# Twelve short items of unread products on TensorE, in the last turn of a four-layer attention kernel

## The chip, the cores and the metric

The kernel runs on one core of one Trainium2 chip. The metric is the device time of one execution in microseconds: the median of three runs, and beside it one profiled execution, of which every row below is taken. The engines are TensorE (PE; its weight loads are PEld), VectorE (DVE), ScalarE (ACT), GpSimd (POOL) and the DMA queue of SyncE (SP).

## The reference

Sixteen sequences x of 256 x 128 pass through four layers that attend to a context of 64 x 128 per sequence:

- layer 0: RMS norm, 16 heads of width 64, softmax, output product, x added
- layer 1: 16 heads of width 8 with biases and a causal mask, x added, layer norm, a GELU feed-forward part of width 512, added to the normed value
- layer 2: one head of width 128 (softmax of q k^T), x added
- layer 3: 16 heads of width 8 with a key mask, an output product, x added, layer norm, a ReLU feed-forward part of width 512, layer norm again

All of it is f32. The result is the output of layer 3, 16 x 256 x 128.

## The kernel before, in words

Two sequences (g = 0, 1) make one turn, so there are eight turns (t = 0 to 7). Each turn is cut into named items: "front" items (layer 0 and the attention of layer 1) and "back" items (the feed-forward part of layer 1, layers 2 and 3). `ORDER` holds, for each engine, the order of the items written out by hand, for three sections: "first", "loop" (seven passes) and "last". A pass of the loop weaves the back of one turn with the front of the next. The section "last" has only the back of turn 7, with nothing woven in; a name ending in "-" belongs to the turn before, one in "+" to the next. `sections` runs each engine through its list, so every engine has one fixed queue, and semaphores alone tie the queues together.

TensorE's results go to PSUM in bursts. There are five regions: three "big" ones of 1024 f32 columns and two "small" ones of 512. `bursts` lists the bursts of a section in TensorE's order (an item in `ROOMY` takes a big region in place of a small one), and `place` deals the regions out in rotation, big and small each by itself, starting again at number 0 with each section. It also counts for each region how often it is written and drained. A burst is opened with `open_` (TensorE waits until the region's earlier bursts are all drained), and its last product increments `written`; the engine that reads the region increments `drained`. `ready` makes TensorE wait until a burst is drained, for items that need what was copied out of it.

The items that the prediction speaks of, in TensorE's order of the last section (the number behind the underscore is g; lines are those of the profile):

- y1T (transposes, L1023): layer 1's normed value; y1T_0 is at the end of the last pass of the loop, in small region 0. ScalarE copies it rounded to y_hi (L620), VectorE takes the rest, y_lo = value - y_hi (L858), and that read is the one that drains the region. y1T_1 has a big region.
- h1 (L1165, 24 products of 256 columns for both g): up-projection as three products of high and low parts. It waits for y_lo. ScalarE applies GELU (L597). f1 (L1305): down-projection. VectorE adds the bias and y (L869) to get x2.
- x2T (L1023), s2 (L1313, L1317), p2T (L1324), o2 (L1331): layer 2. ScalarE copies x2T (L550), with the closing layer norm of the turn before, norm4- (L614), between its two copies; VectorE takes the row maxima, ScalarE the exponentials.
- q3T (L1023), s3 (L1234: 4 products of a mask, one for each of four row groups; L1238: 16 products on 32 rows each), max3 (L1158), st3 (L1252, L1256, L1260): layer 3's scores twice, once for the row maxima (VectorE, L783, two reductions for each g) and once transposed for the exponentials (ScalarE, L586). s3 and st3 take two big regions each.
- pv3 (L1271), at3 (L1280), a3T (L1023), w3 (L1031): values, attention, output product.
- y3T (L1023), which waits for the layer norm (VectorE's statistics, a power on GpSimd, L504, and ScalarE's norm, L614), then h3 (L1165) and f3 (L1305), built as h1 and f1. Behind f3 come the last layer norm and the store, without TensorE.

`ident_bf` is a 128x128 identity in bf16, `causal` the causal mask in bf16, [128, 2, 64]; both are used in every turn by layer 1's scores. The item that waits on a region looks like this (L1010 ff.):

```python
def open_(key):
    b = burst(*key)
    pe.wait_ge(drained[b.region], b.is_free())
    return psum[b.region], written[b.region]
```

Of the kernel before, what the change touches and what calls it, by code (L numbers as in the profile page):

```python
# [21 lines left out]
KL = 64  # L22
# [4 lines left out]
P = 128  # L27
# [13 lines left out]
BANKS_SMALL, SMALL = 2, 512  # L41
# [18 lines left out]
def each(name, ring):  # L60

    return {"%s_%d" % (name, g): [(name, g, 0, ring)] for g in SEQS}


def each_tiles(name, ring):
    return {"%s_%d" % (name, g): [(name, g, t, ring) for t in TS] for g in SEQS}


def both_halves(name, ring):

    return {"%s_%d" % (name, g): [(name, g, half, ring) for half in range(2)] for g in SEQS}


FRONT = {
    "ctxT": [("ctxT", 0, 0, "small")], "fold_k_0": [("fold_k", 0, 0, "big")], "fold_k_1": [("fold_k", 0, 1, "big")],
    "ctx1": [("ctx_k1", 0, 0, "small"), ("ctx_v1", 0, 0, "small")],
    **each("xnT", "small"), **each("fold_v", "big"),
    **each_tiles("s0", "big"), **each("max0", "small"), **each_tiles("sub0", "more s0"), **each_tiles("p0T", "big"),
    **each("o0", "small"), **each("x1T", "small"), **each("q1", "small"), **both_halves("s1", "big"),
    **each("max1", "small"), **both_halves("st1", "big"), **each("pv1", "small"), **each("at1", "small"),  # L80
    "ctx3": [("ctx_k3", 0, 0, "small"), ("ctx_v3", 0, 0, "small")],
}
BACK = {
    **each("y1T", "small"), **each("h1", "big"), **each("f1", "small"), **each("x2T", "small"), **each("s2", "small"),
    **each("p2T", "small"), **each("o2", "big"), **each("q3T", "small"), **both_halves("s3", "big"), **each("max3", "small"),
    **both_halves("st3", "big"), **each("pv3", "small"), **each("at3", "small"), **each("a3T", "small"), **each("w3", "small"),
    **each("y3T", "small"), **each("h3", "big"), **each("f3", "small"),
}

WEIGHTS = {  # L90
    "wvT": [("wvT", 0, 0, "big")], "wvo_0": [("wvo", 0, 0, "big")], "wvo_1": [("wvo", 0, 1, "big")],
    "l1_wT": [("l1_wT", 0, 0, "big")], "l12_w": [("l12_w", 0, 0, "big")], "l3_small_t": [("l3_small_t", 0, 0, "small")],
    "l3_b": [("l3_b", 0, 0, "small")], "l3_rep": [("l3_rep", 0, 0, "small")], "l3_full": [("l3_full", 0, 0, "small")],
}
# [27 lines left out]
    },  # L122
    "last": {
# [13 lines left out]
}  # L137

FRONT_ITEMS = {*FRONT, *WEIGHTS, "squares", "bias_sums", "xn", "sums0_0", "sums0_1", "mask", "key_blocks1", "key_blocks3",
               "stats1", "norm1", "st1_00", "st1_01", "st1_10", "st1_11"}
# [7 lines left out]
def items(section, turn, engine):  # L150

    for word in ORDER[section][engine].split():
        name = word.rstrip("+-")
        t = turn + (section == "loop" and name in FRONT_ITEMS) + word.count("+") - word.count("-")
        if 0 <= t < TURNS:
            yield name, t


def bursts(section, turn):

    return [(name, g, part, t, "big" if s in ROOMY[section] and ring == "small" else ring)
            for s, t in items(section, turn, "tensor") for name, g, part, ring in {**WEIGHTS, **FRONT, **BACK}[s]]


class Burst:
# [16 lines left out]
def place(at, order, writes, drains):  # L182


    used = {"big": 0, "small": 0}
    for name, g, part, t, ring in order:
        if ring.startswith("more"):
            first = at[(ring.split()[1], g, part, t)]
            region, before = first.region, first.drains
        else:  # L190
            count = BANKS_BIG if ring == "big" else BANKS_SMALL
            region = (ring, used[ring] % count)
            used[ring] += 1
            before = drains[region]
            drains[region] += 1
        writes[region] += 1
        at[(name, g, part, t)] = Burst(region, writes[region], before)


def build(nc, I, out):  # L200
# [3 lines left out]
    with ctx:  # L204
        def sb(name, shape, dt=f32):
            return ctx.enter_context(nc.sbuf_tensor(name, shape, dt))
# [11 lines left out]

        writes, drains, at = {r: 0 for r in regions}, {r: 0 for r in regions}, {}
        place(at, PROLOGUE, writes, drains)  # L220
        for section, turn in passes():
            place(at, bursts(section, turn), writes, drains)
# [9 lines left out]
        def of_each(name, stage):  # L232
# [7 lines left out]
        wo0, wkT, wqT, wvT = (early[:, n * HEADS * DKV:(n + 1) * HEADS * DKV].rearrange("p (c n) -> p c n", n=D)  # L240
                              for n in range(3, 7))
# [41 lines left out]
        ident_bf = sb("ident_bf", [P, P], bf16)  # L283
# [5 lines left out]
        causal = sb("causal", [P, 2, KL], bf16)  # L289
# [677 lines left out]
        def _(pe):  # L967
            mm = nc.tensor.matmul

            def open_pro(key):  # L970
                b = at[key + (0,)]
                if b.drains:
                    pe.wait_ge(drained[b.region], b.is_free())
                return psum[b.region], written[b.region]
# [19 lines left out]
            for part in range(2):  # L994
                ps, full = open_pro(("wqk", 0, part))
# [10 lines left out]
            def stages(turn):  # L1006
                def burst(*key):
                    return at[key + (turn,)]
# [6 lines that stand above are left out]
                def ready(key):  # L1015
                    b = burst(*key)
                    pe.wait_ge(drained[b.region], b.is_drained())
# [27 lines left out]
                def fold_values_weights(part):  # L1045
                    ready(("wvT", 0, 0))
                    ps, full = open_(("wvo", 0, part))
                    r = slice(part * DKV, (part + 1) * DKV)
                    for c in range(PAIRS):
                        last = mm(ps[:, c * D:(c + 1) * D], wvT[r, c, :], wo0[r, c, :], start=True, stop=True)  # L1050
                    last.then_inc(full, 1)
# [54 lines left out]
                def context3():  # L1106
# [12 lines left out]
                                      wv2T[:, :], start=True, stop=True)  # L1119
                    last.then_inc(full, 1)  # L1120

                def context_T():
                    pe.wait_ge(c_loaded, 32 * (turn + 1))
                    ps, full = open_(("ctxT", 0, 0))
                    nc.tensor.transpose(ps[:, 0:P], c_in[:, :], ident[:, :]).then_inc(full, 1)
# [209 lines left out]
                def input_T(g):  # L1335
                    pe.wait_ge(xn_ready, turn * G + g + 1)
                    transpose_tiles(("xnT", g, 0), lambda t: xn[:, g, t, :])

                named = {"wvT": values_weights_T, "wvo_0": lambda: fold_values_weights(0), "wvo_1": lambda: fold_values_weights(1),
                         "l1_wT": l1_weights_T, "l12_w": l12_weights, "l3_small_t": l3_small_T, "l3_b": l3_wq_wk,  # L1340
                         "l3_rep": l3_repeat_columns, "l3_full": l3_repeat_rows,
                         "ctx3": context3, "ctxT": context_T,
                         "fold_k_0": lambda: keys0(0), "fold_k_1": lambda: keys0(1), "ctx1": context1,
                         **of_each("fold_v", values0), **of_each("xnT", input_T),
# [18 lines left out]
                return named  # L1363

            sections("tensor", stages)


# [23 lines left out]
```

## Time and profile before

| what | value |
|---|---|
| median of 3 runs | 656.07 us (656.01 to 657.92) |
| the profiled execution's own time | 656.31 us |
| its span, first to last instruction | 654.5 us |
| mean granted TensorE clock | 0.973 |
| busy share of the span: PE, PEld, DVE, ACT, POOL | 91%, 72%, 62%, 55%, 27% |
| chain that ended last, share on PE | 84% |

A time of the trace is in us from the start of the span. In the summary of 40 slices one slice is 16.4 us. A row of the timeline merges equal instructions that follow each other: start, duration from the first start to the last end, engine, line, operation, output<-inputs, size, count, and in brackets the idle time ahead of it and what ended it. Matmuls are pipelined: the next one starts before the record of the one before has ended.

### The profile page before, as it was taken

What the parts mean: (1) busy time and instruction counts of PE and PEld (TensorE: products, weight loads), DVE (VectorE), ACT (ScalarE), POOL (GpSimd) and SP (SyncE); (2) the same over time, 40 slices, a digit from 0 to 9 for tenths busy, and PEclk for the clock granted to TensorE, in tenths of its full rate; (3) what the DMA queues carried; (4) which work ended last, traced back from release to release, by engine and by line L of the source; (5) the groups of instructions that cost most, each with busy time, mean ns of one, the idle gap of its engine ahead of it and who ended that gap; (6) DMA issues with size and microseconds to landing.
All of it is one profiled execution on the core that took longest, in us unless ns stands there. A gap on an engine that the chain in (4) does not pass through costs nothing.

```text
span 654.5 us, 13834 instructions
## 1 busy us (share of the span) xinstructions
PE 597.4 (91%) x5474; PEld 474.3 (72%) x5474; DVE 404.1 (62%) x1023; ACT 357.1 (55%) x720; POOL 178.4 (27%) x182
## 2 busy tenths in 40 slices
PE   3898899999999999999999999999999999997853
PEld 3766686779686887779686977778686977676543
DVE  2494567476866677476856677586756676562421
ACT  2543366366636667366736666376636665467232
POOL 4030114023150405123241406023331407023032
PEclk9999899999999999999999999999999999999577
DMA  7400000000000000100010000100010000000000
GB/s 219 80 1 18 2 9 1 18 3 1 2 25 18 1 2 1 41 3 1 1 41 3 1 2 1 43 1 1 2 42 3 1 2 12 7 2 2 1 17 16
DMA packets 18624, 10.48 MB, mean 16 GB/s; under 512 B 3328, under 2 KB 17920, under 8 KB 18560
## 3 DMA queue, kind: packets, MB, share of 16 engines
q1 hardware_dynamic: 18560, 9.58, 5.4%
q8 instruction: 45, 0.74, 0.5%
q14 instruction: 19, 0.16, 0.1%
HBM read 7.48 MB, written 2.10 MB: 15 GB/s over the span
## 4 chain that ended last, share of the span: by engine, by line
PE 84%; DVE 5%; ACT 5%; issue 2%; POOL 1%; DMA 1%; POOLq 0%; DVEq 0%; SPq 0%; ACTq 0%
PE ps_big L1165 14%; PE ps_small L1206 8%; PE ps_small L1305 6%; PE ps_big L1238 5%; PE ps_big L1256 5%; PE ps_big L1149 4%; PE ps_big L1197 4%; PE ps_big L1132 4%; PE ps_small L1023 4%; PE ps_big L1305 3%; PE ps_big L1271 3%; PE ps_big L1185 2%; PE ps_small L1271 2%; PE ps_small L1214 1%; ACT probT L586 1%
## 5 line engine op out<-in xcount | busy, mean ns | idle before, releaser
L783 DVE TENSOR_REDUCE nmax<-ps_big 128x16 f32<-128x1024 f32 x96 | 114.6, 1222 | 88.1 <-PE ps_big L1238 67.7
L586 ACT ACTIVATE probT<-ps_big 128x1024 f32<-128x1024 f32 x64 | 62.1, 1021 | 88.3 <-PE ps_big L1260 88.3
L497 POOL TENSOR_TENSOR early<-early,rsum 128x1024 f32<-128x1024 f32 x16 | 44.1, 2754 | 160.6 <-DVE rsum L815 160.6
L597 ACT ACTIVATE hT<-ps_big,cols 128x256 f32<-128x256 f32 x128 | 49.4, 483 | 16.3 <-PE ps_big L1165 16.3
L504 POOL TENSOR_TENSOR rstd<-var,half_power 128x4 f32<-128x4 f32 x24 | 24.4, 1016 | 110.7 <-DVE var L837 110.7
L1206 PE MATMUL ps_small<-fold_v,probT 128*128 128x128 f32 x448 | 53.0, 277 | 0.0
L614 ACT ACTIVATE pre<-pre,shift,rstd 128x128 f32<-128x128 f32 x96 | 39.5, 484 | 24.7 <-POOL shift L505 24.7
L1206 PEld LDWEIGHTS ps_small<-fold_v,probT 128*128 128x128 f32 x448 | 51.1, 192 | 2.3 <-issue 2.3
L493 POOL TENSOR_TENSOR rs<-ms,half_power 128x4 f32<-128x4 f32 x8 | 8.1, 1018 | 143.0 <-DVE ms L762 143.0
L1165 PE MATMUL ps_big<-y_hi,up_hi 128*128 128x256 f32 x128 | 39.1, 306 | 1.7 <-DVEq L861 1.7
L814 DVE TENSOR_REDUCE sums<-early 128x16 f32<-128x1024 f32 x32 | 38.0, 1187 | 1.1 <-DVE x L869 1.1
L1165 PE MATMUL ps_big<-y_hi,up_lo 128*128 128x256 f32 x128 | 37.0, 289 | 0.0
L1165 PE MATMUL ps_big<-y_lo,up_hi 128*128 128x256 f32 x128 | 36.9, 288 | 0.0
L1238 PE MATMUL ps_big<-k_blocks,qT 32*128 32x256 f32 x512 | 36.7, 403 | 0.0
L1256 PE MATMUL ps_big<-qT,k_blocks 32*128 32x256 f32 x512 | 35.8, 395 | 0.0
L550 ACT ACTIVATE probT<-ps_big 128x1024 f32<-128x1024 f32 x32 | 31.0, 1021 | 8.4 <-PE ps_big L1197 8.4
L550 ACT ACTIVATE nmaxT<-ps_small 128x256 fp32r<-128x256 f32 x18 | 6.9, 384 | 48.7 <-PE ps_small L1158 48.7
L572 ACT ACTIVATE early<-ps_big 128x1024 f32<-128x1024 f32 x32 | 31.0, 1022 | 2.7 <-PE ps_big L1185 1.6
L1132 PE MATMUL ps_big<-ctxT,wqk 128*128 128x128 f32 x256 | 31.1, 275 | 0.4 <-ACT ctxT L550 0.4
L1197 PE MATMUL ps_big<-ident,early 128*128 128x128 f32 x256 | 30.6, 273 | 0.0
L1132 PEld LDWEIGHTS ps_big<-ctxT,wqk 128*128 128x128 f32 x256 | 29.8, 192 | 0.6 <-ACT ctxT L550 0.6
L1149 PE MATMUL ps_big<-wvo,ctxT 128*64 128x512 f32 x128 | 29.4, 599 | 0.7 <-ACT early L572 0.7
(259 smaller groups left out, 1403.3 us busy)
## 6 DMA issues: line engine op xcount, KB each, us to landing
x_in<-x SPq DMA_DIRECT2D x8, 256.0 KB, 2.7
out<-pre SPq DMA_DIRECT2D x8, 256.0 KB, 2.4
early<-L_xattn_wk SPq DMA_DIRECT2D x1, 512.0 KB, 3.7
early<-L_xattn_wq SPq DMA_DIRECT2D x1, 512.0 KB, 4.6
early<-L_xattn_wv SPq DMA_DIRECT2D x1, 512.0 KB, 6.9
early<-L_xattn_wo SPq DMA_DIRECT2D x1, 512.0 KB, 8.3
c_in<-ctx SPq DMA_DIRECT2D x8, 64.0 KB, 2.2
m_in<-mask_Bx1x1xS_if SPq DMA_DIRECT2D x8, 64.0 KB, 3.2
```

Source lines behind the costliest of these rows:

```text
L497: pool.tensor_tensor(out=prob[:, g, 1, :].rearrange("p (h k) -> p h k", k=KL), in0=prob[:, g, 1, :].rearrange("p (h k) -> p h k", k=KL), i ...
L586: act.activation(probT[l][:, g, 4 * half:4 * half + 4, :], psum[b.region][:, :].rearrange("p (c q) -> p c q", q=QL), ACT.Exp, scale=scale) ...
L597: last = act.activation(hT[:, g, c, :], psum[b.region][:, c * QL:(c + 1) * QL], ACT.Gelu if l == "1" else ACT.Relu, bias=col(("b1_c%d" if ...
L783: return dve.tensor_reduce(out=nmax[l][:, g, part * HEADS:(part + 1) * HEADS], in_=ps[:, :].rearrange("p (h k) -> p h k", k=KL), op=ALU.ma ...
L1132: last = mm(ps[:, n * P:(n + 1) * P], wqk[:, 8 * half + n, :], ctxT[:, :], start=True, stop=True)
L1149: last = mm(ps[half * KL:(half + 1) * KL, c * D:(c + 4) * D], ctxT[:, g * KL:(g + 1) * KL], wvo[:, half, c:c + 4, :], start=True, stop=True)
L1165: last = mm(out, lhs[a], rhs[b], start=(n == 0), stop=(n == 2))
L1197: last = nc.tensor.transpose(ps[:, c * P:(c + 1) * P], prob[:, g, t, c * P:(c + 1) * P], ident[:, :])
L1206: last = mm(ps[:, t * D:(t + 1) * D], probT["1"][:, g, c, t * P:(t + 1) * P], fold_v[:, g, c, :], start=(c == 0), stop=(c == PAIRS - 1))
L1238: last = mm(banks[s][:, t * QL:(t + 1) * QL], qT[l][group(s), g, t * P:(t + 1) * P], k_blocks[l][group(s), g, :, :], start=False, stop=Tru ...
L1256: mm(banks[s][:, c * QL:(c + 1) * QL], k_blocks[l][group(s), g, 2 * c:2 * c + 2, :], qT[l][group(s), g, :], start=False, stop=False, skip_ ...
L1305: last = mm(ps[:, t * D:(t + 1) * D], hT[:, g, c, t * P:(t + 1) * P], w[:, c, :], start=(c == 0), stop=(c == CHUNKS_FF - 1))
```

## The change

In the last section TensorE gets twelve items `idle_0` to `idle_11`, each of 1 to 20 bf16 products of 128x512 (identity times the mask, spread by a zero stride). `place` gives such an item the small region that the next burst in a small region will get, without counting a write or a drain; the item waits, as each burst does, until that region is drained. It increments no semaphore, and no one reads what it writes; the next burst in that region overwrites it. The three other engines are as before.

```diff
     "last": {
-        "tensor": ("y1T_1 h1_0 h1_1 f1_0 f1_1 x2T_0 x2T_1 s2_0 s2_1 p2T_0 p2T_1 o2_0 o2_1 q3T_0 s3_0 q3T_1 s3_1 max3_0 st3_0 "
-                   "max3_1 st3_1 pv3_0 pv3_1 at3_0 at3_1 a3T_0 a3T_1 w3_0 w3_1 y3T_0 y3T_1 h3_0 h3_1 f3_0 f3_1"),
+        "tensor": ("idle_0 y1T_1 idle_1 h1_0 h1_1 f1_0 f1_1 x2T_0 idle_2 x2T_1 s2_0 idle_3 s2_1 idle_4 p2T_0 p2T_1 o2_0 o2_1 q3T_0 idle_5 s3_0 q3T_1 idle_6 s3_1 max3_0 idle_7 st3_0 "
+                   "max3_1 idle_8 st3_1 pv3_0 idle_9 pv3_1 at3_0 at3_1 a3T_0 a3T_1 w3_0 w3_1 idle_10 y3T_0 y3T_1 idle_11 h3_0 h3_1 f3_0 f3_1"),
...
+IDLE_PRODUCTS = (3, 3, 1, 1, 3, 2, 3, 3, 2, 3, 20, 2)
+IDLE = {"idle_%d" % n: [("idle", n, 0, "idle")] for n in range(len(IDLE_PRODUCTS))}
...
-            for s, t in items(section, turn, "tensor") for name, g, part, ring in {**WEIGHTS, **FRONT, **BACK}[s]]
+            for s, t in items(section, turn, "tensor") for name, g, part, ring in {**WEIGHTS, **FRONT, **BACK, **IDLE}[s]]
...
     for name, g, part, t, ring in order:
+        if ring == "idle":
+            region = ("small", used["small"] % BANKS_SMALL)
+            at[(name, g, part, t)] = Burst(region, writes[region], drains[region])
+            continue
...
+                def keep_busy(n):
+
+                    ps, _ = open_(("idle", n, 0))
+                    for _ in range(IDLE_PRODUCTS[n]):
+                        mm(ps[:, 0:SMALL], ident_bf[:, :], causal[:, 0, :].unsqueeze(1).broadcast_to([P, SMALL // KL, KL]),
+                           start=True, stop=True)
```

## Rows read from the trace of the kernel before

**Rows 1.** The page, 40 slices of the span: granted TensorE clock in tenths
```profile
PEclk9999899999999999999999999999999999999577
```

**Rows 2.** Stretches: start:end, length, busy (count) of each engine, clock, DMA, GB/s
```profile
65.90:69.30 3.40, 3.40 (x37) 3.29 (x37) 0.49 (x3) 3.09 (x10) 0.77 (x1) 1.00 0.00 0
69.40:72.60 3.20, 3.20 (x32) 1.30 (x24) 2.04 (x10) 0.60 (x1) 0.14 (x1) 0.50 0.00 0
...
602.00:605.20 3.20, 1.83 (x10) 1.27 (x12) 0.71 (x4) 2.92 (x12) 0.00 (x0) 1.00 0.00 0
...
605.30:618.80 13.50, 10.90 (x84) 6.70 (x82) 6.97 (x13) 2.18 (x5) 1.27 (x1) 0.50 0.00 0
619.00:629.00 10.00, 6.85 (x80) 4.47 (x80) 2.98 (x9) 4.61 (x7) 0.00 (x0) 1.00 0.01 2
629.20:639.30 10.10, 5.52 (x24) 5.12 (x25) 1.57 (x9) 3.86 (x10) 6.21 (x6) 0.50 0.10 28
```

**Rows 3.** Timeline, y1T to f1, the clock at 1.00
```profile
590.98 0.44 PE L1023 MATMUL ps_small<-ident,pre 128*128 128x128 f32 x2 [1.06 <-ACT pre L614]
591.26 0.38 PE L1023 MATMUL ps_big<-ident,pre 128*128 128x128 f32 x2
...
591.93 0.42 DVE L858 TENSOR_TENSOR y_lo<-ps_small,y_hi 128x256 fp32r<-128x256 f32 x1 [1.03 <-ACT y_hi L620]
...
592.47 0.39 PE L1165 MATMUL ps_big<-y_hi,up_hi 128*128 128x256 f32 x1 [0.83 <-DVEq L861]
...
595.83 3.84 PE L1305 MATMUL ps_big<-w2T,hT 128*128 128x128 f32 x32 [0.23 <-ACT hT L597]
```

**Rows 4.** Timeline, 512-column products of layer 0's scores in the first turn
```profile
87.04 0.40 PE L1165 MATMUL ps_big<-fold_k,xn_lo 128*128 128x512 f32 x1
87.27 0.40 PE L1165 MATMUL ps_big<-fold_k,xn_hi 128*128 128x512 f32 x1
```

**Rows 5.** Timeline, p2T_0 (clock 1.00) and q3T_0 to max3_1 (clock 0.50)
```profile
604.17 0.33 PE L1324 MATMUL ps_small<-ident,prob 128*128 128x128 f32 x1 [0.94 <-ACT prob L606]
...
606.48 0.69 PE L1023 MATMUL ps_small<-ident,x 128*128 128x128 f32 x2 [0.22 <-DVEq L895]
...
608.04 1.92 PE L1238 MATMUL ps_big<-k_blocks,qT 32*128 32x256 f32 x16
...
609.90 0.69 PE L1023 MATMUL ps_small<-ident,x 128*128 128x128 f32 x2
...
610.01 2.36 DVE L783 TENSOR_REDUCE nmax<-ps_big 128x16 f32<-128x1024 f32 x2 [2.88 <-PE ps_big L1238]
...
615.10 0.62 PE L1252 MATMUL ps_big<-first_row,pen 32*128 32x512 bf16 x4 [0.78 <-DVE nmax L783]
...
617.78 0.69 PE L1158 MATMUL ps_small<-ident,nmax_hl 128*128 128x128 f32 x2
...
617.88 1.94 ACT L586 ACTIVATE probT<-ps_big 128x1024 f32<-128x1024 f32 x2 [3.14 <-PE ps_big L1260]
```

**Rows 6.** Timeline, the same kinds of product at clock 1.00 (loop; st3_1 to pv3_1)
```profile
570.05 1.15 PE L1238 MATMUL ps_big<-k_blocks,qT 32*128 32x256 f32 x16
...
619.05 0.40 PE L1252 MATMUL ps_big<-first_row,pen 32*128 32x512 bf16 x4 [0.58 <-DVE nmaxT L700]
...
620.48 1.07 PE L1271 MATMUL ps_small<-probT,v_blocks 128*32 128x256 f32 x16
...
622.61 1.07 PE L1271 MATMUL ps_big<-probT,v_blocks 128*32 128x256 f32 x16 [1.07 <-issue]
```

**Rows 7.** Chain of waits, the last w3 products: start, us, what, count
```profile
627.12 0.73 PE ps_big L1031 x4
```

**Rows 8.** Timeline, y3T, the first product of h3, f3
```profile
633.22 1.11 PE L1023 MATMUL ps_big<-ident,pre 128*128 128x128 f32 x4 [5.39 <-ACT pre L614]
...
634.89 0.58 PE L1165 MATMUL ps_big<-y_hi,up_hi 128*128 128x256 f32 x1 [0.56 <-DVEq L861]
...
639.85 1.95 PE L1305 MATMUL ps_big<-w_ff,hT 128*128 128x128 f32 x16
```

More of the change, by code:

```diff
@@ L1337, in input_T @@
                     transpose_tiles(("xnT", g, 0), lambda t: xn[:, g, t, :])
-                named = {"wvT": values_weights_T, "wvo_0": lambda: fold_values_weights(0), "wvo_1": lambda: fold_values_weights(1),
+                named = {**{name: (lambda n=n: keep_busy(n)) for n, name in enumerate(IDLE)},
+                         "wvT": values_weights_T, "wvo_0": lambda: fold_values_weights(0), "wvo_1": lambda: fold_values_weights(1),
                          "l1_wT": l1_weights_T, "l12_w": l12_weights, "l3_small_t": l3_small_T, "l3_b": l3_wq_wk,
```

## The prediction

> **What bounds the kernel now.** I read the summary of the whole span first: the granted clock is full in every slice except a little at the start and in the last slices [rows 1]. The second view, stretches cut at the changes of that clock, shows what the last turn meets: clock 1.00 up to 605.2 us, 0.50 from there to 618.8, 1.00 to 629, 0.50 to 639.3 [rows 2]. These are the two levels, 2.4 and 1.2 GHz. Ahead of the first fall TensorE was busy 1.83 us of 3.2; ahead of the second it ran its last products at 627.6 and then had none until 633.22 [rows 2, 7, 8]. One fall, early in the run, came after a stretch with TensorE busy 3.40 of 3.40 us, much of it on products only one column wide [rows 2] while the full clock lasted; so a full busy row is no promise that the clock stays. The third view, the timeline of the last turn, shows why it matters: outside the last turn other work fills TensorE's waits, but here only the back half of one turn is left, a chain in which TensorE, ScalarE and VectorE hand on to each other, so nearly every microsecond of product time is a microsecond of the end. The same 16 score products take 1.92 us at the low clock and 1.15 at the full [rows 5, 6].
>
> **The change, part by part.** It adds 46 bf16 products, 128x512 each, in twelve items of 3, 3, 1, 1, 3, 2, 3, 3, 2, 3, 20 and 2. It adds no DMA, nothing on another engine, and no semaphore increment. What it can do: hold the clock up, push real items back, or both.
>
> *Price of one product.* The nearest rows are 128x512 products of full height, which start 0.23 us after each other at full clock [rows 4]; I take 0.235. At the low clock I double the streaming and take 0.43 (an estimate: the 24 products of h3, 256 columns each, fill 4.96 us there, 0.21 each [rows 8]).
>
> *idle_0 and idle_1 cost.* Each idle item waits until its region is drained. idle_0 takes small region 0, which y1T_0 has just filled. That region is free only when VectorE's y_lo has read it, at 591.93 + 0.42 = 592.35 us. Today y1T_1, in a big region, doesn't wait for that: it runs at 591.26, 0.28 after y1T_0, and h1_0 starts at 592.47 [rows 3]. After the change: idle_0 from 592.4, 3 x 0.235 = 0.7; y1T_1, 0.28; idle_1, 0.7; h1_0 at 594.1, **1.6 us later**. Behind it are h1, f1 and x2T, back to back on TensorE but for 0.23 us [rows 3], so the delay reaches the end in full. ScalarE's y_hi of the second sequence and its table load also move by 1.8 us and end ahead of h1_0's products; the statistics of the turn before slip on VectorE too, but their normalising stands behind x2T_0 on ScalarE anyway. Bounds: +0.5 if the region wait didn't bind (1.7 us of TensorE work from 591.26 on, less the 1.2 us it waited), +3.0 if the clock fell at this wait (6 x 0.43 + 0.4). I take 1.6, because the wait is in the code and the other end needs a fall that the trace doesn't show there.
> By the Trainium skill (TensorE: Matmul & The Clock Gate, "Back-to-back issue gap") a 512-column product takes 216 ns; this delay would be 1.5 us by an estimate from it, and the sum 0.1 better.
>
> *idle_2, 3, 4 and 9: nothing.* idle_2 lies under the wait of x2T_1 for VectorE's second sum; idle_3 under ScalarE's normalising and x2T_1 copy; idle_4 (0.7 us) in the 0.94 us before p2T_0; idle_9 (0.7) in the 1.07 us before pv3_1 [rows 5, 6]. Their regions were drained well before. Without the cover each costs its length, 0.24 to 0.7.
>
> *idle_5 to idle_8: hidden at full clock.* They lie under the copy of q3T_0, under VectorE's 1.2 us reductions (2.36 for two [rows 5]) and under the copy of max3_1. At the low clock they fit less well: q3T_1 and three products take 0.4 + 1.3 = 1.7 us, and so do max3_0 and idle_7, while the first of the two reductions beside them, whose end the next item waits for, is done after some 1.4 (0.1 to start, 1.2, 0.1 to hand over): +0.3 each, together +0.6, the other two about even.
>
> *If the clock stays full from 605 to 619.* q3T_0: 0.69 to 0.44, **-0.25**. s3_0: 1.92 to 1.15 for the 16 products and 0.61 to 0.40 for the four mask products: **-0.98** [rows 5, 6]. s3_1 the same, less 0.1 because VectorE still reduces and splits s3_0: **-0.88**. st3_0: from 615.10 to 617.78 today, 2.68, against 1.43 at full clock (619.05 to 620.48): -1.25; max3_1 -0.25; but st3_1 then waits for a region that ScalarE's 0.97 us exponential empties, 0.15 given back: **-1.35**. Sum **-3.5**. Late next here: the reductions and the exponentials. Bounds: 0 (clock falls as before, +0.6 for the idle items) to -3.9 (no loss to either).
>
> *idle_10: 20 products, 4.7 us.* They start at 627.6, when the last w3 product has been issued, and end at 632.3; y3T_0 waits for ScalarE until 633.22 anyway [rows 7, 8]. 0.9 us is to spare: free as long as one product takes under (633.22 - 627.6)/20 = 0.28 us. idle_11 (0.47) lies under y_hi and y_lo.
>
> *If the clock stays full behind it.* y3T to h3: -0.25 (a pair of transposes again 0.69 to 0.44). h3 to f3_0 is 634.89 to 639.85 = 4.96 today; the same step of layer 1 at full clock is 592.47 to 595.83 = 3.36, where the copy of ScalarE ends it [rows 3, 8]: -1.60. Together **-1.85**. f3 itself and the tail to the store contain nothing that changes.
>
> **Sum:** +1.6 - 3.5 - 1.85 = -3.75 us. The profiled execution took 656.31 us (span 654.5), so 652.56; the median of the runs shown is 0.24 lower, so **652.3 us**, with 651.1 to 653.6 for this case.
>
> **The rivals.**
> *One fall is left (B).* The idle items still wait between short bursts, with gaps of 0.2 to 0.5 us around them, and the stretch round s2 and p2T stays the thinnest: narrow products of 64 and 128 columns plus four of mine. The shortest low stretch shown is 3.4 us (69.3 to 72.7, between rows at 1.00) [rows 2]. At 1.92/1.15 = 1.67 it costs up to 3.4 x (1 - 1/1.67) = 1.4, and 0.3 for idle items that no longer fit: 654.0 us. Against it: my items add 0.95 us of full-width streaming in the 3 us ahead of the old fall. Chance 0.16.
> The Trainium skill (TensorE: Matmul & The Clock Gate, "A second HAM failure mode: psum-queue depth-cycling") says that micro-idles between groups of products, as a kernel cycles through PSUM banks, make the clock swing between its levels. By that rule, the first fall of this trace agrees, having no gap over 0.94 us in front.
> *The filler does not count (C), the change doesn't do what it says.* The clock falls at 605 as before, only the dense run of 20 works: +1.6 + 0.6 - 1.85 = +0.35, 656.4 us. For it: the early fall at full busy share. Against it: those products were one column wide, mine have 512. Chance 0.10.
> *Slower (D): the run of 20 at the low clock.* If the clock is low when idle_10 starts, 20 x 0.43 = 8.6 us reach to 636.2 instead of 633.22, +3.0; with +1.6 and +0.6: +5.2, 661.3 us. It decides at 0.28 us a product. Against it: from 619 to 629 the clock is full today, without any filler [rows 2]. Chance 0.07.
> *idle_0 costs only 0.5 (E):* 651.2 us. Against it: the region number. Chance 0.07.
>
> **How the numbers follow.** The forecast has 0.60. A measurement of this kernel can tell about 0.3% (2.0 us) from no change, so "faster" means under 654.1: the forecast, E and half of B, 0.75. "Same": the other half of B and C, 0.18. "Slower": D, 0.07. The range takes in A, E and B with the bounds of the +1.6 and of the fit: 650.8 to 655.4; C and D, 0.17, are left out.
>
> **What would show it.** Granted clock 1.00 from 592 to past f3's products, with one fall after them. idle_0 at 592.4 and h1_0 near 594.1, waiting for nothing but TensorE. s3_0, s3_1 and st3_0 with records of 0.28 to 0.4 us, VectorE's reductions 1.2 us apart. The last idle_10 product issued about 0.9 us before y3T_0, and f3_0 3.4 us behind h3_0. Wrong would be: a 0.50 stretch before 640; a y3T_0 that waits for TensorE and not for ScalarE; h1_0 at 592.5 or after 595.

## The result and the profile after

Over 22 executions of each kernel the changed one takes 655.16 us in the median (651.80 to 657.14), the one before 658.67 (656.00 to 660.68). The ratio is 0.9953, 95% interval 0.9939 to 0.9967: 3.1 us faster, 2.2 to 4.0 (the two medians lie 3.5 us apart). The profiled execution of the changed kernel took 651.80 us, with a span of 650.0 (654.5 before).

The page's row of granted clock and the stretches of the last turn (columns as in [rows 2]) after the change:

```profile
PEclk9999999999999999999999999999999999999997
```

```profile
590.00:604.00 14.00, 11.68 (x83) 9.52 (x84) 3.91 (x16) 8.70 (x20) 3.86 (x5) 1.00 0.01 2
604.00:620.00 16.00, 13.58 (x150) 7.84 (x151) 7.64 (x16) 7.36 (x19) 1.26 (x1) 1.00 0.00 1
620.00:642.00 22.00, 16.72 (x118) 11.76 (x118) 7.10 (x30) 7.08 (x18) 6.59 (x7) 1.00 0.05 13
642.80:652.00 9.20, 0.00 (x0) 0.00 (x0) 0.00 (x0) 1.65 (x4) 2.65 (x3) 0.50 0.11 29
```

Both falls of [rows 2], at 605.2 and 629, are gone; the only one left in the last turn comes when TensorE has finished. The timeline shows the head of the turn (the product of `keep_busy` is L1134, the old L1023 is L1031 here and L1165 is L1180):

```profile
590.71 0.44 PE L1031 MATMUL ps_small<-ident,pre 128*128 128x128 f32 x2 [1.05 <-ACT pre L622]
...
592.14 0.82 PE L1134 MATMUL ps_small<-causal,ident_bf 128*128 128x512 bf16 x3 [0.99 <-DVE y_lo L866]
592.80 0.38 PE L1031 MATMUL ps_big<-ident,pre 128*128 128x128 f32 x2
593.02 0.81 PE L1134 MATMUL ps_small<-causal,ident_bf 128*128 128x512 bf16 x3
593.48 0.47 PE L1180 MATMUL ps_big<-y_hi,up_hi 128*128 128x256 f32 x1
...
596.92 3.84 PE L1320 MATMUL ps_big<-w2T,hT 128*128 128x128 f32 x32 [0.22 <-ACT hT L605]
```

idle_0 is released by VectorE's y_lo (L866), y1T_1 stands behind it, and h1_0 starts 2.77 us after y1T_0 where it was 1.49 [rows 3]. The middle and the end of the turn, the same view:

```profile
607.45 0.44 PE L1031 MATMUL ps_small<-ident,x 128*128 128x128 f32 x2 [0.41 <-DVEq L903]
607.72 0.59 PE L1134 MATMUL ps_small<-causal,ident_bf 128*128 128x512 bf16 x2
...
608.59 1.03 PE L1253 MATMUL ps_big<-k_blocks,qT 32*128 32x256 f32 x16
...
611.03 0.40 PE L1249 MATMUL ps_big<-pen,first_row 32*128 32x512 bf16 x4 [0.40 <-DVE nmax L791]
...
613.74 0.40 PE L1267 MATMUL ps_big<-first_row,pen 32*128 32x512 bf16 x4
...
616.43 0.40 PE L1267 MATMUL ps_big<-first_row,pen 32*128 32x512 bf16 x4 [0.34 <-ACT probT L594]
...
625.04 4.48 PE L1134 MATMUL ps_small<-causal,ident_bf 128*128 128x512 bf16 x20
630.59 0.66 PE L1031 MATMUL ps_big<-ident,pre 128*128 128x128 f32 x4 [1.07 <-ACT pre L622]
...
635.38 2.05 PE L1320 MATMUL ps_big<-w_ff,hT 128*128 128x128 f32 x16 [0.22 <-ACT hT L605]
```

A pair of transposes takes 0.44 and not 0.69, the 16 score products 1.03 and not 1.92 [rows 5]; s3_1 (611.03) is released by VectorE's reduction, as before, and st3_1 (616.43) now by ScalarE's exponential, where it waited for VectorE's copy of nmaxT [rows 6]; y3T_0 still waits for ScalarE, 1.07 us after the last filler product. This table, from the same timelines, takes the turn apart; each figure is a difference of starts, and the end is that of the span:

| stretch | before | after | change |
|---|---|---|---|
| y1T_0 to f1_0 | 4.85 | 6.21 | +1.36 |
| f1_0 to q3T_0 | 10.65 | 10.53 | -0.12 |
| q3T_0 to st3_0 | 8.62 | 6.29 | -2.33 |
| st3_0 to st3_1 | 3.95 | 2.69 | -1.26 |
| st3_1 to y3T_0 | 14.17 | 14.16 | 0.0 |
| y3T_0 to f3_0 | 6.63 | 4.79 | -1.84 |
| f3_0 to the end | 14.68 | 14.64 | 0.0 |
| y1T_0 to the end | 63.55 | 59.31 | -4.2 |

The length in the last line, from the start of y1T_0 to the end of the span, is called the last turn below. In executions of the changed kernel without a fall in it, it repeats to 0.01 us (d3 and d4 below), so it tells single parts apart, which the times of whole executions, 5 us apart, do not.

### The profile page after: what moved, and what is told of

Read it like the earlier page. It is cut to its first block, busy times and chain, and to the rows that moved or that the text cites. A ratio compares the mean times of both kernels' runs of the same rounds, so it can differ in the third digit from the quotient of the medians.

```text
span 650.0 us, 13926 instructions
## 1 busy us (share of the span) xinstructions
PE 600.3 (92%) x5520; PEld 474.1 (73%) x5520; DVE 403.4 (62%) x1023; ACT 356.7 (55%) x720; POOL 178.4 (27%) x182
## 4 chain that ended last, share of the span: by engine, by line
PE 84%; DVE 5%; ACT 5%; issue 2%; POOL 2%; POOLq 0%; DVEq 0%; ACTq 0%
PE ps_big L1180 14%; PE ps_small L1221 8%; PE ps_small L1320 6%; PE ps_big L1271 5%; PE ps_big L1253 5%; PE ps_big L1164 4%; PE ps_big L1212 4%; PE ps_big L1147 4%; PE ps_small L1031 4%; PE ps_big L1320 3%; PE ps_small L1286 2%; PE ps_big L1286 2%; PE ps_big L1200 2%; PE ps_small L1229 2%; PE ps_big L1246 1%
## 5 line engine op out<-in xcount | busy, mean ns | idle before, releaser
L1180 PE MATMUL ps_big<-y_hi,up_hi 128*128 128x256 f32 x128 | 38.1, 298 | 0.7 <-DVEq L869 0.7
L1180 PE MATMUL ps_big<-y_hi,up_lo 128*128 128x256 f32 x128 | 36.1, 282 | 0.0
L1180 PE MATMUL ps_big<-y_lo,up_hi 128*128 128x256 f32 x128 | 35.9, 281 | 0.0
L1253 PE MATMUL ps_big<-k_blocks,qT 32*128 32x256 f32 x512 | 34.9, 387 | 0.0
```

The lines of the kernel that those rows point to most:

```text
L1180: last = mm(out, lhs[a], rhs[b], start=(n == 0), stop=(n == 2))
L1253: last = mm(banks[s][:, t * QL:(t + 1) * QL], qT[l][group(s), g, t * P:(t + 1) * P], k_blocks[l][group(s), g, :, :], start=False, stop=Tru ...
```

## Experiments

**Theory:** the gain is the clock, the loss is the wait and the products ahead of h1_0, and the parts add. **Rivals:** a fall of the clock is left in the last turn; the fillers at the head (idle_0, idle_1) also hold the clock; the run of 20 (idle_10) is so long that it nearly delays y3T_0. All ratios are against the kernel before.

**a1, the changed kernel again.** No edit.

> The changed kernel once more. Theory (the forecast's mechanism: +1.3 us at idle_0 and idle_1, -3.7 from s2 to st3, -1.85 from y3T to h3): 3 to 4 us under the kernel before in the median. Rival (the gain was luck of one execution, the clock falls in most others as before): 0 to 1.5 us under it, and a trace with a 0.50 stretch between 595 and 630 us.

Median 654.91 us, ratio 0.9937 (0.9910 to 0.9963), no low stretch in the last turn, which took 59.32. The mechanism is not one execution's luck.

**a2, without idle_0 and idle_1.**

```diff
-        "tensor": ("idle_0 y1T_1 idle_1 h1_0
+        "tensor": ("y1T_1 h1_0
```

> idle_0 and idle_1 left out, the other ten kept. Theory (these two only cost, by the wait for the region of y1T_0 and 6 products): 1.3 us faster than the changed kernel, h1_0 starting 1.5 us after y1T_0 again instead of 2.8. Rival (they hold the clock for h1 and f1): no faster than the changed kernel or up to 1 us slower, with a 0.50 stretch that begins between 589 and 596 us in the trace or in the lower granted clock of most runs.

Ratio 0.9917 (0.9887 to 0.9948), median 652.85. h1_0 starts 1.49 us after y1T_0, so the two items do cost what was said. The profiled execution had a short fall all the same, not at the head but from o2 to s3:

```profile
596.00:609.00 13.00, 11.64 (x83) 9.38 (x83) 3.76 (x18) 9.24 (x26) 2.50 (x3) 1.00 0.01 2
609.60:612.60 3.00, 2.88 (x20) 1.52 (x22) 0.99 (x4) 0.38 (x1) 1.26 (x1) 0.52 0.00 0
613.00:645.00 32.00, 25.96 (x235) 17.19 (x227) 12.71 (x38) 11.83 (x24) 6.21 (x6) 1.00 0.03 9
```

It took 1.0 us of the 1.4 that the head gave back (a3, below, has no such fall and takes 57.94): last turn 58.96. The rival (these items hold the clock for h1 and f1) is not seen: both run at 1.00.

**a3, idle_0 behind y1T_1, with 4 products in small region 1; idle_1 left out.**

```diff
-        "tensor": ("idle_0 y1T_1 idle_1 h1_0
+        "tensor": ("y1T_1 idle_0 h1_0
-IDLE_PRODUCTS = (3, 3,
+IDLE_PRODUCTS = (4, 3,
-            region = ("small", used["small"] % BANKS_SMALL)
+            region = ("small", 1 if g == 0 else used["small"] % BANKS_SMALL)
```

> idle_0 stands behind y1T_1, has 4 products and writes to small region 1, which was drained before; idle_1 is left out. Theory (the cost is the wait and the products ahead of h1_0, not the filler as such): like the version without both, 1.3 us faster than the changed kernel, h1_0 within 0.1 us of its old place. If the filler also holds the clock there: up to 1 us faster than the version without both. Rival (any filler here delays h1_0 by its length): 0.4 us faster than the changed kernel.

Median 652.65 us, ratio 0.9911 (0.9885 to 0.9938); last turn 57.94, 1.37 less than the changed kernel. The filler fits into the wait for y_lo:

```profile
593.26 0.44 PE L1031 MATMUL ps_small<-ident,pre 128*128 128x128 f32 x2 [1.06 <-ACT pre L622]
593.54 0.38 PE L1031 MATMUL ps_big<-ident,pre 128*128 128x128 f32 x2
593.76 1.03 PE L1134 MATMUL ps_small<-causal,ident_bf 128*128 128x512 bf16 x4
594.75 0.38 PE L1180 MATMUL ps_big<-y_hi,up_hi 128*128 128x256 f32 x1
```

h1_0 at 594.75 is 1.49 us after y1T_0, to 0.01 us the old distance.

**c1, only the region of idle_0.** The third hunk of a3 alone: idle_0 stays ahead of y1T_1 with its 3 products.

> The changed kernel with one edit: idle_0 writes to small region 1, drained long before, at its old place and with its 3 products; idle_1 as it was. Theory (the 1.3 us at the head of the last turn are the wait for y1T_0's region, and the 6 products alone would nearly fit under the wait for y_lo): h1_0 starts 1.8 to 2.0 us after y1T_0 in place of 2.77 (1.49 before the change), and from y1T_0 to the end 58.3 to 58.5 us. Rival (the products are the cost): 2.7 us and 59.3.

Last turn 58.45, h1_0 after 1.90 us. So of the 1.28 us by which h1_0 had moved, 0.87 are the wait for y1T_0's region and 0.41 the products. Ratio 0.9901 (0.9872 to 0.9929), over four executions. At f1_0 the two shares are 0.86 and 0.50 us.

**a4, only idle_10 and idle_11,** and **b1, only idle_2 to idle_9** (the other names taken out of the list).

> Only idle_10 (20 products) and idle_11 are kept. Theory (parts add up; this part is worth 1.85 us): 1.6 to 2.0 us under the kernel before, clock 0.50 from about 605 to 619 us as before and then 1.00 to the end of f3. Rival (the run of 20 at the low clock delays y3T_0): slower than before by up to 3 us; seen in y3T_0 waiting for TensorE.

> Only idle_2 to idle_9 are kept, the filler between s2 and pv3. Measured from the start of y1T_0 to the end of the span (before 63.5 us, changed kernel 59.3). Theory (parts add up: -3.7 here, -1.85 for idle_10 and 11, +1.3 for idle_0 and 1): 59.8 us if no fall is left there, 0.50 from about 20 us before f3 on as before. Rival (one fall of 3.4 us is left in some executions, as the trace without idle_0 and 1 had it): 60.9 us.

a4: ratio 0.9969 (0.9946 to 0.9992). y3T_0 to f3_0 takes 4.78 us, as in the changed kernel and 1.85 less than before, and y3T_0 waits 1.07 us for ScalarE, so the run of 20 isn't in the way. The last turn, though, is 62.81, 0.74 and not 1.85 under the 63.55: the low stretch in the middle lasted 17 us in this execution, from 608 to 625, against the 13.6 of [rows 2]. Two more executions of the kernel before (d1 and d2, below) have a middle stretch as long as a4's; beside them the last turn is 1.46 to 1.49 us shorter, and y3T_0 to f3_0 went from 6.27 to 4.78. So the part adds as it should, but it is worth 1.5 to 1.85 us, by where the second fall lies. b1: ratio 0.9944 (0.9925 to 0.9963), last turn 60.56, with one short fall from o2 to s3, as in a2, and y3T_0 to f3_0 at 6.36: between the theory's 59.8 and the rival's 60.9.

**b2, idle_10 with 40 products.**

```diff
-IDLE_PRODUCTS = (3, 3, 1, 1, 3, 2, 3, 3, 2, 3, 20, 2)
+IDLE_PRODUCTS = (3, 3, 1, 1, 3, 2, 3, 3, 2, 3, 40, 2)
```

> idle_10 has 40 products in place of 20. Theory (20 products end about 1.1 us before y3T_0 is ready and step by 0.215 us): 20 x 0.215 = 4.3 us more, less 1.2 spare: y3T_0 waits for TensorE, and from y1T_0 to the end of the span 62.4 us in place of 59.3. Rival (the products are not one behind the other, or the hardware lets transposes pass): under 1 us longer.

```profile
626.81 8.80 PE L1134 MATMUL ps_small<-causal,ident_bf 128*128 128x512 bf16 x40
635.45 0.60 PE L1031 MATMUL ps_big<-ident,pre 128*128 128x128 f32 x4
```

The row of y3T_0 has no wait in brackets any more: it is held by TensorE's own queue. y3T_0 comes 3.08 us later after y1T_0 (42.96 against 39.88), the last turn is 62.32. The step of one product is (8.80 - 4.48)/20 = 0.216 us, so 20 of them leave 4.32 - 3.08 = 1.24 us to spare.

**d1, d2 (before), d3, d4 (changed): more profiled executions.** No edits.

> The kernel before, one more profiled execution, read from the start of y1T_0 to the end of the span (63.55 us in the first). Theory (its falls of the clock lie at other places in other executions and cost less there, so the gain of the change differs by execution): 62.5 to 64 us. Rival (the last turn always takes 63.5, and all of the difference between executions lies ahead of 120 us): 63.4 to 63.7.

> The changed kernel, one more profiled execution, from y1T_0 to the end of the span. Theory (in a part of the executions one fall is left, between o2 and s3 or at the wait of idle_0): 59.3 us where none is left, 60.3 to 61.3 with one. Rival (the last turn is always free of falls): 59.3.

> As the execution ahead of it: 62.5 to 64 us by the theory, 63.4 to 63.7 by the rival.

> As the execution ahead of it: 59.3 us without a fall, 60.3 to 61.3 with one by the theory; 59.3 by the rival.

Last turn before: 64.30 and 64.27, beside the 63.55 shown first, so both are over the 62.5 to 64 expected; changed: 59.32 and 59.31, beside 59.31 and 59.32 (a1). In these four executions of the changed kernel no fall was left in the last turn, while the falls of the kernel before lie differently from one to the next. In d2 one ends only after 626:

```profile
594.00:608.00 14.00, 10.38 (x77) 9.01 (x77) 4.24 (x18) 9.95 (x25) 3.97 (x5) 1.00 0.01 2
610.00:626.80 16.80, 14.06 (x122) 8.84 (x120) 6.55 (x12) 4.36 (x7) 1.26 (x1) 0.52 0.00 1
627.50:636.00 8.50, 4.35 (x36) 2.75 (x36) 3.90 (x16) 1.82 (x4) 0.88 (x1) 1.00 0.00 0
```

The start of y1T_0, however, is 591.0, 592.8 and 594.8 us in the three of before and 590.7, 592.5, 593.5 and 594.5 in the four of the changed kernel. VectorE's first sum with x out of a small region (the second turn's) moves with it: 120.8 and 124.6 us for 591.0 and 594.8, 470.2 us apart in both. So nearly all of the 4 us between executions of one kernel arises ahead of 120 us. The timeline shows it in the set-up bursts of the first 25 us. First the execution of [rows 2], then d2:

```profile
12.61 2.06 PE L1000 MATMUL ps_big<-early 64*128 64x128 f32 x32 [1.41 <-DVE early L666]
...
16.10 1.05 PE L1038 MATMUL ps_big<-ident,early 128*128 128x128 f32 x8
16.98 3.74 PE L1132 MATMUL ps_big<-ctxT,wqk 128*128 128x128 f32 x32
...
21.09 3.50 PE L1050 MATMUL ps_big<-early 64*128 64x128 f32 x32
```

```profile
12.61 3.78 PE L1000 MATMUL ps_big<-early 64*128 64x128 f32 x32 [1.53 <-DVE early L666]
...
17.91 1.91 PE L1038 MATMUL ps_big<-ident,early 128*128 128x128 f32 x8
19.61 4.92 PE L1132 MATMUL ps_big<-ctxT,wqk 128*128 128x128 f32 x32
...
24.91 3.50 PE L1050 MATMUL ps_big<-early 64*128 64x128 f32 x32
```

The first burst starts at the same time in both and takes 1.7 us longer in d2, the two behind it 0.9 and 1.2 us longer. In d1 the first is as slow as in d2 and the others are as fast as above, and its L1050 burst starts at 22.89. From L1050 to y1T_0 it is 569.9 us in all three, so these bursts hold the whole difference, 3.8 us. They take the times of products at the low and at the full clock (the eight transposes 1.91 or 1.05 us), so it is most likely the clock again; that is read from the durations, as the profile's clock column says 1.00 over this stretch in both executions.

**b3, c2: filler at the start too.** VectorE fills prob2T with ones at once, and TensorE multiplies it, unread, while it waits for the first weights and in two waits behind them. b3 is the changed kernel with the second run of filler ahead of the scaled weights; c2 is the kernel before with that run moved behind their transposes, with 4 products:

```diff
+            dve.memset(prob2T[:, :, :], 1.0).then_inc(warm, 1)
             dve.wait_ge(keys_in, 3 * 16)
...
+            def warm_up(n):
+                for _ in range(n):
+                    mm(psum[("small", 0)][:, 0:2 * P], prob2T[:, 0, :], prob2T[:, :, :], start=True, stop=True)
+
+            pe.wait_ge(warm, 1)
+            warm_up(6)
             pe.wait_ge(pool_consts, 2)
...
+            warm_up(4)
             pro_ready(("wkT", 0, 0))
...
+            warm_up(2)
             pe.wait_ge(pool_consts, 5)
```

> The changed kernel with further unread products on ones ahead of the first weights and in the two waits of the prologue. Theory (the spread of 5 us between executions of one kernel comes from the state of the clock in the first 35 us, which shifts all that follows, and not from the last turn): the spread over executions shrinks to about 2 us and the median falls by 2 to 3 us against the changed kernel; y1T_0 starts near 590 us. Rival (the spread comes from the DMAs of the start or from the last turn): spread and median as in the changed kernel, or slower by the length of the filler, 1 to 2 us.

> The kernel before, last turn untouched, with unread products on ones at the start: 6 ahead of the first weights, 4 in the wait for the copy of wqT, 2 in the last wait of the prologue. Theory (most of the spread between executions is the clock's state in the first 35 us): median 1.5 to 2.5 us under the kernel before, with y1T_0 at 590 to 592 us; from y1T_0 to the end 62.8 to 63.6 us as before. Rival (the start does not matter): median and spread of the kernel before.

Neither did what was expected. b3: median 654.29, ratio 0.9936, spread 3.7 us; c2: median 656.98, ratio 0.9978 (0.9958 to 0.9999), spread 3.6 against 4.8 for the 17 executions of before beside it, y1T_0 at 593.9 and not under 592, last turn 62.82. c2's median is 1.6 us lower, the interval of its ratio reaches from nothing to 2.8 us, and the spread stays; the profile of c2 has a further fall from 31 to 34 us, where there is no filler.

b3 showed something else. The last turn of the changed kernel took 61.30 us there, with a fall left from 607 to about 614:

```profile
608.00:609.00 1.00, 0.88 (x6) 0.61 (x5) 0.17 (x1) 0.64 (x4) 0.00 (x0) 0.50 0.00 0
609.30:615.90 6.60, 5.79 (x47) 3.18 (x47) 3.15 (x6) 0.77 (x2) 1.26 (x1) 0.67 0.00 0
```

**b4, c3, c4: a3's last turn with such a start.** b4 has b3's start, c3 has c2's, and c4 adds to c3 an item of 2 products ahead of q3T_0 and one product each to idle_4 and idle_6.

> The same start, with idle_0 behind y1T_1 in the free region and without idle_1. Theory (both gains add): 1.4 us below the version with the warm start alone, some 6 to 8 us under the kernel before in the median. Rival: no better than one of the two alone.

> idle_0 behind y1T_1 in the free region, idle_1 left out, and the start with its filler moved into the wait for the copy of wqT. Theory: the 32 products behind that wait take 2.1 us in every execution; median 650.5 to 651.5 us, under the version with the first kind of start. Rival (no filler reaches the clock there): as that version or slower.

> The same with more filler round the step where a fall was left in some executions: a new idle_12 of 2 products ahead of q3T_0, and 4 in place of 3 in idle_4 and idle_6. Theory (what is left of the spread is one fall in o2 to s3, worth 1 to 2 us): no execution over 652 us, median 0.3 us lower at most. Rival (the products no longer fit in the gaps of 0.3 to 0.4 us): 0.1 to 0.4 us slower, each item's successor waiting for TensorE.

Medians 651.64, 652.40 and 652.41 us; ratios 0.9902 (0.9879 to 0.9924), 0.9917 (0.9893 to 0.9941) and 0.9904 (0.9876 to 0.9932): with six executions each they can't be told from each other or from a3 (0.9911). Last turns 57.93, 60.09 (a fall of 6.8 us left, from o2 to q3T_1) and 57.97. The four products more in c4, each in a gap, cost nothing; whether they remove the fall for good isn't shown by one profile. c3's median is over the 651.5 expected, and four of c4's six executions are over the 652 expected, up to 652.83.

What to take from these: a3 (0.9911) and c1 (0.9901) beat both kernels, each by a small edit of the changed one, and their last turns, 57.94 and 58.45 us against 59.31, show why.

## Why the prediction was right or wrong

**The time, wrong in its base.** I forecast 652.3 us with 651.1 to 653.6 for the forecast's own case; measured is 655.16, 1.6 us outside, and over the 654.1 that I had set for "faster". It is still inside the wider range of 650.8 to 655.4, at its very end, but that range was made wide for a fall that is left and for a cheaper idle_0, and neither is why the time is long. The step that failed is the one from the profiled execution to the median, "the median of the runs shown is 0.24 lower". The median of 22 executions of the unchanged kernel is 658.67, 2.6 us over the 656.07 of the three, which were not typical. With 658.67 in its place the same sum gives 654.9, 0.2 off. I put no term for the difference between executions, though one of the three was 1.8 us off. In its place the runs showed that the set-up bursts of the first 25 us shift everything behind them by up to 3.8 us.

By the change alone the forecast was -3.75 us; measured are -3.1 (2.2 to 4.0) over all executions, and -4.2 between the two profiled last turns (4.2 to 5.0 over the seven of d1 to d4, a1 and the two first). That the whole executions gain less than the last turns is not explained: a fall left in some of them, and more early starts by chance among those of the kernel before, would both do it, and no run separates the two.

**idle_0 and idle_1: mechanism right, size too big.** Forecast +1.6 us, measured +1.28 at h1_0 and +1.36 at f1_0. I had the products at 0.235 and they step by 0.216 (0.12 less over six), and the pair of transposes between the two items takes 0.22 us, not 0.28; the rest is in how h1_0's first products follow. The Trainium skill (TensorE: Matmul & The Clock Gate, "Back-to-back issue gap") gives 216 ns as the gap of an isolated product of 512 columns; the trace agrees, with 0.216 us in runs of 20 and 40. The lower bound, +0.5 if the region wait didn't bind, was measured in c1: +0.41 at h1_0, +0.50 at f1_0.

**605 to 619: right.** Forecast -3.5, measured -0.12 - 2.33 - 1.26 = -3.71. The -0.12 is o2, which ran at the low clock before (its eight products take 0.93 us now, 1.23 then); the forecast had no term for it. q3T_0 to st3_0 was forecast as -0.25 - 0.98 - 0.88 = -2.11, and the step of st3 as -1.35. What is late next is as said: the reduction and the exponential release s3_1 and st3_1. The size holds for the execution that it was read from. Beside d1 and d2, where the low stretch is 17 us long, f1_0 to y3T_0 is 4.85 us shorter and not 3.72.

**idle_10 and what follows: right.** Forecast -1.85, measured -1.84 against the first profile and -1.48 against d1 and d2, where the second low stretch is shorter; y3T_0 waits for ScalarE. The spare was 1.24 us and not 0.9, from the same step of 0.216.

**No cost for idle_2 to idle_9:** right at full clock; f1_0 to q3T_0 and st3_1 to y3T_0 did not grow.

**The rivals.** B, one fall left, is real but seldom seen: with idle_0 and idle_1 ahead of h1_0 it was seen in 1 of 7 profiled executions (b3; not in the first, a1, b2, c1, d3, d4). That fall was 6.8 us long, not the 3.4 forecast, and cost 2.0 us and not 1.7; one of 3.4 us, in a2, cost 1.0. Without those two items at the head it was seen in 3 of 6 (a2, b1, c3; not in a3, b4, c4). That may mean that the fillers at the head shift the rest into a better place, or nothing; the counts are too small. The 22 executions of the changed kernel also say that a fall is the lesser case: 12 have a mean granted clock of 0.991 or 0.992, and the profiled ones at that level (the first, a1, b2, b4, c1, d4) had no fall in the last turn; the three slowest, 656.4 to 657.1 us, have 0.979 to 0.982. The Trainium skill (TensorE: Matmul & The Clock Gate, "A second HAM failure mode: psum-queue depth-cycling") says that micro-idles between groups of products make the clock swing; by that rule, the trace agrees in b3 as far as it goes, where TensorE's gaps in the four us ahead of the fall are 0.22 and 0.18 us. The first profile of the changed kernel has the same two gaps at 601.4 and 603.2 us and no fall behind them, so the gaps alone don't decide it. C and D didn't happen: the filler counts, and the run of 20 stays at the full clock. E's price was right (c1), its condition not.

**Open:** what decides which clock the set-up bursts get in an execution; what sets the chance of the fall from o2 on; and how little filler would do, as no run varied the number of products in idle_2 to idle_9 downwards.

## What to carry to other kernels

Where a chain of engines hands on with short products, filler in TensorE's waits can keep the clock up, and the real products behind it get shorter: 3.7 us here for 18 products (idle_2 to idle_9) that cost nothing themselves. But a filler needs a destination that is free: look up who drains the region and when, as a filler that waits for the newest burst's reader turns an overlap into a chain (0.87 of the 1.28 us by which h1_0 moved here). And judge such a change by a length inside the trace that repeats, not by the time of three executions, when the executions of one kernel lie 5 us apart.

## What the runs showed of the hardware

- 128x512 bf16 products of full height step by 0.216 us at the full clock, from a run of 20 and one of 40; the f32 ones of the same size step by 0.23 [rows 4].
- Transposes follow the granted clock as other products do: a pair takes 0.44 us at 1.00 and 0.69 at 0.50 [rows 5].
- The same program meets the falls of the clock at other places from one execution to the next: the last turn of the kernel before took 63.55, 64.30 and 64.27 us (62.82 in c2), that of the changed one 59.31 or 59.32 four times, as long as no fall was in it.
- The set-up bursts of the first 25 us take different times in executions of one program (2.06 or 3.78 us for the first), and y1T_0, some 570 us behind them, carries the difference: 591.0, 592.8 and 594.8 us.
